# Hybrid block on one core: state-space stage rewritten, feed-forward bias product in three stacked parts, one wait split in two

### What is the reference?

```python
x = x + attention(layernorm(x))
x = x + ffn(layernorm(x))
x = x + state_space(layernorm(x))
x = x + ffn(layernorm(x))

# state_space: 4 heads of 64, state 128, convolution of 4 taps
zxbcdt = x @ W_in.T                         # z 256, xBC 512, dt 4
dt = softplus(zxbcdt[..., 768:] + dt_bias)
xBC = silu(causal_conv(xBC, conv_w) + conv_b)   # xs 256, Bm 128, Cm 128
decay = exp(dt * -exp(A_log))
h = h * decay + (dt * xs) (x) Bm            # step by step along the sequence
y = h . Cm + D * xs
y = y * silu(z); y = y * rsqrt(mean(y*y) + eps) * norm_w
out = y @ W_out.T

# ffn: one shared and 8 routed experts, all computed, top 2 weighted
h = silu(x @ w1a + b1a) * (x @ w1b + b1b)
out = sum_e share_e * (h_e @ w2_e + b2_e)
```

### What does the change do?

State-space stage:

- The four-tap convolution of the 256 x channels goes into the projection: per tile 12 float32r passes with weights `w_in * tap`, over input shifted by 0 to 3 columns, then one pass for the convolution bias, and 3 passes for z as before, now all in `rows_in`, tile by tile. Only the 256 channels of B and C are still convolved by VectorE, straight out of PSUM.
- The triangle of decays is made by a scan of VectorE over decays that a DMA has spread over all partitions through DRAM, in place of GpSimd's steps, two passes of TensorE and an exponential.
- `D * xs` is made by GpSimd (`xD`), and enters the sum through one product with the identity, in place of four products with `Ddiag`. The part of the state is added to `xD` by VectorE ahead of that product.
- The softplus chain runs once per sequence, not twice; the normalised rows are made by ScalarE, their low parts by GpSimd.
- The order is new: the transposes of `y` of tile n stand at the end of tile n on TensorE, and the gate of tile n on VectorE follows the next state and the taps.
- A loop turn holds two sequences; the first and the last three are written out.

Feed-forward stage: the bias product (9x128 by 9x512, float32) becomes one float32r product with K = 73 (high, low and high parts at partitions 0, 32 and 64); the gate chain gets three more small VectorE instructions, ScalarE one more copy of 128x512. The hidden product of the first half waits for the silu (`f_s`), only the second half for the weighting (`f_w`).

At the start, eight more scaled copies, eight transposes and four copies out of PSUM make the tap weights.

```diff
 # TensorE, feed-forward
             def hidden(g, p, par):
...
-                    reached(pe, s["f_w%d" % k], g * NX + p - 1)
...
                     for j in range(2):
+                        reached(pe, s["f_w" if j else "f_s"], g * NX + p - 1)
...
-                        pe.matmul(PS[:, 4, :], b2[:], cwT[:].rearrange("e t p -> e (t p)"), start=True, stop=False)
+                        pe.matmul(PS[:, 4, :], b2r[:], cw3[:], start=True, stop=False)
 # TensorE, state-space
+            def rows_in(b, t, par):
...
+                pe.matmul(PS[:, 2, 0:DI], ones_r[0:LOW + 1, :], cbx[:], start=True, stop=False)
+                for w in range(TAPS):
+                    c = slice(PADW - PAD + w + t * P, PADW - PAD + w + (t + 1) * P)
+                    mm3(pe, PS[:, 2, 0:DI], kx[:, 0, par, c], kx[:, 1, par, c], wth[:, w, :], wtl[:, w, :],
+                        start=False, stop=(w == PAD))
+                c = slice(PADW + t * P, PADW + (t + 1) * P)
+                mm3(pe, PS[:, 2, DI:2 * DI], kx[:, 0, par, c], kx[:, 1, par, c], wzh[:], wzl[:]).then_inc(s["m_xz"], 1)
...
+            def intra(b, t):
...
+                pe.matmul(PS[:, 5, 0:DI], ident, xD[:, t % 2, :], start=True, stop=False)
+                pe.wait_ge(s["m_mt"], n + 1)
+                pe.wait_ge(s["m_xdt"], n + 1)
+                for h in range(H):
+                    m = pe.matmul(PS[:, 5, h * HD:(h + 1) * HD], MT[:, h, :], xdt[:, t % 2, h, :], start=False, stop=(h == H - 1))
+                m.then_inc(s["m_ie"], 1)
...
+            def turn(n, t):
                 pe.wait_ge(s["m_y4"], n + 1)
+                reached(pe, s["m_x"], n)
...
+            def sequence(b, par, first):
...
+                    if t > 0:
+                        inter(b, t)
                     if not (first and t == 0):
                         leave(n - 1)
+                    if not last:
+                        if t == 0:
+                            rows_t2(b + 1, 0)
+                        if t == 1:
+                            steps(b + 1)
+                        if t == 4:
+                            sums(b + 1, 1 - par)
+                    if more and c == 0:
+                        project(nb, nh, 0, par if hf == 0 else 1 - par)
+                    if more and c == 2:
+                        project(nb, nh, 1, par if hf == 0 else 1 - par)
+                    if not (last and t == T - 1):
+                        rows_in(*follow(b, t, par))
+                    intra(b, t)
+                    if t < T - 1:
+                        state(b, t)
...
+                    if not (last and t == T - 1):
+                        front(*follow(b, t, par)[:2])
+                    turn(n, t)
 # VectorE, state-space
+            def tap(b, hf, k, w):
...
+                dve.scalar_tensor_tensor(bcv[:, hf, k, d:HS], PS[:, 0, 0:HS - d], cw[:, 2 + k, w:w + 1],
+                                         bcv[:, hf, k, d:HS], ALU.mult, ALU.add).then_inc(s["m_cn"], 1)
...
+                dve.tensor_tensor_scan(Lx, dB[:, par, t * H:(t + 1) * H, :].rearrange("p h t -> p (h t)"),
+                                       eye4[:].rearrange("p h t -> p (h t)"), 0.0, ALU.mult, ALU.add).then_inc(s["m_L"], 1)
...
+            def from_state(b, t, par):
+                n = b * T + t
+                dve.wait_ge(s["m_in"], b * (T - 1) + t)
+                dve.wait_ge(s["m_xD"], n + 1)
+                for h in range(H):
+                    e = slice(h * HD, (h + 1) * HD)
+                    m = dve.scalar_tensor_tensor(xD[:, t % 2, e], PS[:, 6, e], dec[:, par, 0, t, h:h + 1], xD[:, t % 2, e],
+                                                 ALU.mult, ALU.add)
+                m.then_inc(s["m_y1"], 1)
...
+            def gated(n, t):
+                dve.wait_ge(s["m_ie"], n + 1)
+                dve.wait_ge(s["m_zs"], n + 1)
...
+                dve.tensor_tensor(yb[:, t % 2, :], PS[:, 5, 0:DI], zs[:, t % 2, :], ALU.mult).then_inc(s["m_y4"], 1)
...
+            def sequence(b, par, first, turn_no):
...
+                    if more and c == 3:
+                        tap(nb, nh, 1, 2)
+                    if t > 0:
+                        from_state(b, t, par)
                     if not (first and t == 0):
                         mean_square(n - 1, (t - 1) % T)
+                    mixed(n)
+                    if t in (1, 2, 3) and not last:
+                        softplus(b + 1, 1 - par, (0, 6, 12)[t - 1], (2, 9, 15)[t - 1])
                     if not (first and t == 0):
                         leave(n - 1, (t - 1) % T)
+                    if t < T - 1:
+                        next_state(b, t)
+                    if t in (1, 2, 3) and not last:
+                        softplus(b + 1, 1 - par, (2, 9, 15)[t - 1], (6, 12, 17)[t - 1])
+                    if t in (5, 6) and not (isinstance(b, int) and b >= B - 2):
+                        norm_half(b + 2, t - 5)
+                    if more and c == 0:
+                        tap(nb, nh, 0, 0)
+                    if more and c == 1:
+                        tap(nb, nh, 0, 1)
+                        tap(nb, nh, 0, 2)
+                    if more and c == 2:
+                        tap(nb, nh, 1, 0)
+                        tap(nb, nh, 1, 1)
+                    gated(n, t)
+                    if not (last and t == T - 1):
+                        decay_scan(*follow(b, t, par), turn_no if not (t == T - 1 and par == 1) else turn_no + 1)
```

More of the change, by code:

```diff
@@ L3 @@
 from contextlib import ExitStack
-N_W = 15
-N_TPC = 8
-N_DVE = 11
+N_W = 19
+N_TPC = 12
+N_DVE = 14
 SPN = 15
@@ L135, in hybrid_block_kernel @@
         w2s = part(0, [NX, D])
+        wsc = part(0, [TAPS * 2, D])
         at[:] = [0, 0]
@@ L245, in slot_ahead, with follow, batches, taps_before @@
             return g, p, par, (par * NX + p) % 2
+        def follow(b, t, par):
+            return (b, t + 1, par) if t + 1 < T else (b + 1, 0, 1 - par)
+        def batches(eng, run):
+            run(0, 0, True)
+            with eng.Fori(0, (B - 4) // 2) as i:
+                run(2 * i + 1, 1, False)
+                run(2 * i + 2, 0, False)
+            for b in range(B - 3, B):
+                run(b, b % 2, False)
+        def taps_before(b, hf, k):
+            return b * 18 + hf * 6 + k * (3 + 3 * hf)
         def mm3(pe, dst, ah, al, bh, bl, start=True, stop=True):
@@ L286, in _ @@
                 shares_to_all(0, g, g % 2)
+            for b in range(B):
+                par = b % 2
+                sp_.wait_ge(s["m_dc"], b + 1)
+                reached(sp_, s["m_db%d" % par], 16 * (b // 2))
+                sp_.dma_start(d_dram[par], dT[:]).then_inc(s["m_dw"], 16)
+                sp_.wait_ge(s["m_dw"], 16 * (b + 1))
+                reached(sp_, s["m_L"], (b - 1) * T)
+                sp_.dma_start(dB[:, par].rearrange("p c t -> p (c t)"), d_dram[par].unsqueeze(0).broadcast_to([P, T * H * P])
+                              ).then_inc(s["m_db%d" % par], 16)
             for g in range(NG):
@@ L433, in sequence @@
                 if last:
                     root(b * T + T - 1, T - 1)
-            rows_power_half(0, 0)
-            rows_power_half(0, 1)
-            steps_of_a(0, 0, 0)
-            steps_of_a(0, 0, 1)
-            sequence(0, True, False)
-            with pool.Fori(1, B - 1) as b:
-                sequence(b, False, False)
-            sequence(B - 1, False, True)
+            for b in range(2):
+                for hf in range(2):
+                    rows_power(b, hf)
+            rows_lo_half(0, 0, 0)
@@ L612, in experts @@
+                rows_t(g0 + 0)
+                rows_high(g0 + 0, 0)
+                rows(g0 + 1)
+                rows_t(g0 + 1)
+                rows_high(g0 + 1, 1)
+                gate(g0 + 0)
+                silu(g0 + 0, -3, 0)
+                gate_t(g0 + 0)
+                gate(g0 + 1)
+                silu(g0 + 0, -2, 0)
+                high(g0 + 0, -1, 0)
+                silu(g0 + 0, -1, 0)
+                group(g0 + 0, 0, True, 2)
+                group(g0 + 1, 1, False, 2)
                 with act.Fori(1, NG // 2 - 1) as i:
-                    group(2 * i, 0, False, 2)
@@ L614, in experts, with rows_norm @@
-                    group(2 * i + 1, 1, False, 2)
-                group(NG - 2, 0, False, 1)
-                group(NG - 1, 1, False, 0)
+                    group(g0 + 2 * i, 0, False, 2)
+                    group(g0 + 2 * i + 1, 1, False, 2)
+                group(g0 + NG - 2, 0, False, 1)
+                group(g0 + NG - 1, 1, False, 0)
             experts(0)
-            def rows_both(b, hf):
-                h = slice(hf * HS, (hf + 1) * HS)
-                act.wait_ge(s["m_tr"], b * 2 + hf + 1)
-                act.activation(kh[:, h], PS[:, 1, :], ACT.Copy).then_inc(s["m_kh"], 1)
+            def rows_norm(b, hf):
+                q = b * 2 + hf
+                act.wait_ge(s["m_nm"], q + 1)
+                reached(act, s["m_tr"], q - 1)
```

(172 more changed lines are left out.)

893 lines of the change are left out of this document (451 added, 442 removed).

### Where does the old version spend its time?

One profiled execution on the slowest core, in us unless ns is written; L12 is line 12 of the kernel. 1 busy time (PEld: TensorE's weight loads), 2 busy tenths in 40 slices (PEclk: granted clock), 3 DMA queues, 4 the chain that ended last, 5 costly groups with the idle time before them and its releaser, 6 DMA issues.

```text
span 1710.8 us, 30213 instructions
## 1 busy us (share of the span) xinstructions
PE 1512.2 (88%) x8252; PEld 1236.8 (72%) x8252; DVE 1274.4 (74%) x3565; ACT 988.4 (58%) x1813; POOL 844.3 (49%) x796
## 2 busy tenths in 40 slices
PE   4999999889999999969887888788877999999998
PEld 3888888857777777747676777677666677777776
DVE  4677767567777777668889888888885677777775
ACT  2555555456666666655556655665563566666665
POOL 0301010035555555536656666676673465555554
PEclk9999999979999999968889989998997899999999
DMA  5000000021223212200000000000000233322232
GB/s 159 1 1 0 0 0 0 1 99 61 89 99 99 85 64 98 100 1 1 1 1 1 1 0 1 1 1 1 0 1 12 96 106 111 111 84 89 105 111 68
DMA packets 40407, 79.49 MB, mean 46 GB/s; under 512 B 3937, under 2 KB 23558, under 8 KB 40326
## 3 DMA queue, kind: packets, MB, share of 16 engines
q1 hardware_dynamic: 36284, 76.30, 12.9%
q10 hardware_dynamic: 4042, 2.33, 0.5%
HBM read 73.89 MB, written 4.72 MB: 46 GB/s over the span
## 4 chain that ended last, share of the span: by engine, by line
PE 52%; DVE 21%; issue 13%; ACT 10%; DVEq 2%; DMA 1%; ACTq 1%; POOL 1%; SPq 0%; POOLq 0%
PE PS L249 11%; PE PS L251 10%; PE PS L250 10%; PE PS L780 6%; DVE AF L1495 3%; PE PS L792 3%; ACT AF L560 2%; DVE AF L1340 2%; PE PS L1031 2%; PE PS L1030 2%; DVE PS L1325 2%; ACT AF L528 2%; DVE fst L1245 1%; PE PS L827 1%; DVE fnm L1258 1%
## 5 line engine op out<-in xcount | busy, mean ns | idle before, releaser
L353 POOL TENSOR_TENSOR kl<-AF,kh 128x512 fp32r<-128x512 f32 x288 | 370.6, 1287 | 324.2 <-ACT kh L569 303.2
L1325 DVE SCALAR_TENSOR_TENSOR PS<-PS,b1n,AF 128x512 f32<-128x512 f32 x256 | 194.1, 758 | 140.7 <-ACT AF L560 138.9
L560 ACT ACTIVATE AF<-PS,b1n 128x512 f32<-128x512 f32 x288 | 196.8, 683 | 134.0 <-PE PS L251 130.5
L249 PE MATMUL PS<-AR,w1h 128*128 128x512 f32 x576 | 235.9, 410 | 34.6 <-DVE AF L1340 34.3
L569 ACT ACTIVATE kh<-AF 128x512 fp32r<-128x512 f32 x288 | 181.4, 630 | 87.6 <-PE PS L251 80.3
L251 PE MATMUL PS<-AR,w1l 128*128 128x512 f32 x576 | 229.4, 398 | 0.0
L250 PE MATMUL PS<-AR,w1h 128*128 128x512 f32 x576 | 228.1, 396 | 0.0
L1340 DVE TENSOR_TENSOR AF<-PS,AF 128x512 f32<-128x512 f32 x256 | 177.1, 692 | 14.3 <-DMA AF<-cw_rows 2.6
L1495 DVE SCALAR_TENSOR_TENSOR AF<-AF,cw 128x512 f32<-128x512 f32 x192 | 171.3, 892 | 15.7 <-ACT AF L642 13.8
L249 PEld LDWEIGHTS PS<-AR,w1h 128*128 128x128 f32 x576 | 109.8, 191 | 83.3 <-DVE AF L1340 59.9
L249 PE MATMUL PS<-kh,w2h 128*128 128x512 f32 x288 | 125.3, 435 | 3.5 <-POOL kl L353 3.3
(11 more groups left out here) (246 smaller groups left out, 3655.1 us busy)
## 6 DMA issues: line engine op xcount, KB each, us to landing
AF<-cw_rows SPq DMA_DIRECT2D x128, 512.0 KB, 5.4
X<-in_L_attn_a_Q_dram SPq DMA_DIRECT2D x8, 512.0 KB, 3.7
out_dram<-X SPq DMA_DIRECT2D x16, 256.0 KB, 2.3
AF<-in_L_ffn_rw_dram ACTq DMA_DIRECT2D x1, 1024.0 KB
AF<-in_L_ffn_rw_dram ACTq DMA_DIRECT2D x1, 512.0 KB
cw_rows<-cwT SPq DMA_DIRECT2D x32, 16.0 KB
AF<-in_L_attn_b_W_in_dram ACTq DMA_DIRECT2D x1, 384.0 KB
mk<-in_masks_dram SPq DMA_DIRECT2D x1, 256.0 KB, 3.3
```

What stands on the lines that cost most here:

```text
L249: pe.matmul(dst, ah, bh, start=start, stop=False)
L353: pool.tensor_tensor(gl[:, o, :], gw[:, p % 3, :], fp(gh[:, o, :]), ALU.subtract).then_inc(s["f_lo%d" % k], 1)
L560: act.activation(sil[:, o, :], PS[:, 2 * o, :], ACT.Silu, bias=b1[:, ORD[p], 0:1]).then_inc(s["f_s%d" % k], 1)
L1325: m = dve.scalar_tensor_tensor(gw[:, 0, :] if p == 0 else h, h, b1[:, ORD[p], 1:2], sil[:, o, :], ALU.add, ALU.mult)
```

### What were the times without the change?

| | |
|---|---|
| median of three runs | 1706.52 us (1705.22 to 1709.84) |
| the profiled execution | 1713.05 us, span 1710.8 us |
| busy, share of the span | PE 88%, DVE 74%, ACT 58%, POOL 49% |
| chain that ended last, by engine | PE 52%, DVE 21%, issue 13%, ACT 10% |
| hidden products of the experts, first pass (L249, `w1h`): idle of PE before them | 34.6 us, 34.3 of it ended by DVE's weighting (L1340) |
| DVE product in float32, PSUM source, 128x512 (L1325) | 758 ns |
| granted TensorE clock, mean | 0.947 of full speed |

### Did it help?

New time over old: 1.1058, so slower.

The kernel became slower: 1888.36 us median of 4 runs (1886.62 to 1889.68) against 1707.72 us (1705.22 to 1709.84). The ratio is 1.1058, 95% interval 1.1039 to 1.1077. The forecast was 1671 us.

What follows compares the result with a forecast made beforehand. The prediction took TensorE to lead in feed-forward and a serial TensorE-VectorE loop to set the state-space tile. From 1706 us: feed-forward -35, start +5, state-space -5, giving 1671 us, range 1615 to 1712.

Steps and rivals of the forecast that it cites:

- Three short VectorE steps have room: Feed-forward stages: the three added small VectorE steps, like one more ScalarE copy, fit in without adding time; stages 35 us shorter.
- The saving on the bias product: Feed-forward stages: the float32r bias product saves TensorE about 0.8 us in each of 32 groups, 26 us.
- The split wait: Feed-forward stages: three hidden-product passes (0.7 us) start before the weighting is done; 10 of 34 us idle on TensorE counted.
- The state-space mechanism: State-space stage: the new order is serial, VectorE and TensorE waiting for each other; 8.2 to 8.7 us per tile, stage -5 us.
- TensorE's stretch: State-space stage: TensorE's time from the transposes of y to the state product, put at 5.3 to 5.8 us per tile.
- VectorE's tail: State-space stage: VectorE's part of the serial loop, from next state to gate, put at 2.6 us, with hops 2.9.
- the ring: State-space stage: the serial loop of transposes, state product, next state and gate, put at 8.2 to 8.7 us per tile.
- The way to the other side: State-space stage: loop of 9.3 us per tile as TensorE's clock falls, stage +50 us, kernel about 1726 us; chance of slower 0.17.
- The estimate of VectorE's work: State-space stage: fewer taps and a cheaper gate, against an added scan, bring VectorE from 7.3 to 6.2 us per tile.
- The start: Start of the kernel: making the new tap weights adds about 5 us.

### Why was the prediction wrong?

- **The main cause of the slowdown is two orders of issue, one in each kind of stage.** In the feed-forward stages it is the place of the last gate step on VectorE (the gate steps make the shares of the experts), in the state-space stage the place of the next state. With three gate steps issued at a place and not two, so that the last one comes earlier, the changed kernel took 1789.1 us, not 1888.4. With VectorE's next state moved behind the taps (its part of the convolution) it took 1749.8. With both it took 1647.8, 3.8% below the kernel before (1711.2, timed beside it). Neither edit adds or removes an instruction.
- **"Three short VectorE steps have room" was the step that failed outright.** I forecast 35 us less for the feed-forward stages; they took 91 more. The prediction put the steps at nothing and did not follow where the last one would be issued. Eight steps of the chain, two at a place and two places per expert slot, ended ahead of the third slot's product. With 11 steps the last one fell behind that product, in a cycle of VectorE, ScalarE and TensorE. TensorE stood still 4.1 us in each group (57.0 us in 14 groups). Moving the chain ahead again took 50.9 and 50.3 us from the two stages, so the place was needed for the loss.
- **The place alone isn't the whole size.** Holding back the last step of the kernel before cost 20.7 and 19.5 us per stage, about 40% of that, with TensorE standing still 2.3 us per group. In the changed kernel the late step also took 1.2 us and not 0.2, and ScalarE waited 3.0 us and not 1.8 ahead of the silu that frees it. These are read from the traces; they weren't varied one by one.
- **The saving on the bias product was real on TensorE and did not reach the end.** I counted 26 us for it. From its start to the next pass the product shrank from 1.05 to 0.24 us. But with the chain well placed and both halves of the hidden product waiting for the weighting again, as before the change, the stages were 6 us each longer than before: 12 us lost over both, in place of 26 gained. In the first of them TensorE was busy for 10 us less and idle for 16 us more; in 340 us of it its wait for VectorE's weighting grew from 14.3 to 27.6 us. TensorE was busy 389 of 420 us and I read that as the limit. Which of the added work costs this is not shown: the three VectorE steps, the second ScalarE copy and the wider transposes weren't taken out one by one. One suspect is ScalarE's wait for the normalisation, 1.8 us per group before and 3.3 with three steps at a place. An attempt to shorten it lengthened it to 3.9 us (50.2 us in 13 groups) and cost 8.5 us per stage. So its link to the loss is seen in the waits, and its removal stays untried.
- **The split wait was right in sign and under-sized.** I counted 10 us; putting it back cost about 20 us over both stages.
- **The state-space mechanism was right, two terms of its sum were not.** I said that the new order is serial, TensorE's stretch (5.3 to 5.8 us, from the transposes of y to the end of the state product) plus VectorE's tail (2.6, with hops 2.9), and took these 8.2 to 8.7 us for each of the 64 tiles: 5 us less for the stage. The stage took 642 us, 102 more than that sum (it was 564 before, not 545: my window missed its end).
- **The first of the two terms is TensorE's stretch, the second what lies outside the ring.** The tail was right, 2.6 us on average with its hops, and the stretch was not: it took 7.3. Only the shortest stretches, without passes for the projection of B and C, took 5.7; 29 of 55 have these passes and take 6.4 or more, and at the low clock a stretch took up to 8.8 and once 10.1. With that the turns are 9.47 us on average. This is about 64 us of the 102. The other term: 45.5 us of the stage lie outside the 63 turns; the 8.5 us per tile of the stage before had such a share in them, and the sum for the new order left it out. Less the one turn that 63 are short of 64, this is the rest. A turn of 8.63 us, as I found one, meets the sum by luck: it has a stretch of 7.0 and a tail of 1.6. The way to the other side, at 9.3 us per tile by a falling clock, had the right direction and too small a chance. The mean clock of the whole stage fell little, from 0.88 to 0.86.
- **That ring and not the work made the stage long.** With VectorE's next state issued after softplus, statistics and taps, which fill the time in which it otherwise waits for the state product, the stage took 505 us for the same passes. Of the 137 us, 84 are TensorE's idle time (147 to 63 us) and 53 are its busy time, at a clock of 0.95 instead of 0.86.
- **The estimate of VectorE's work was right in sign and too careful.** VectorE fell from 7.4 to 5.6 us per tile (I said from 7.3 to 6.2), with the scan at 1.26 us (1.1) and the taps at 0.74 (0.76). Well ordered, the new state-space stage is worth 56 us (564 to 508 us in the kernel with both edits). The start cost 6.4 us (5).

### What carries over to other kernels?

A step added to a paced chain must be followed to the place where its last part is issued, not only weighed by its duration: 0.2 us of work behind the wrong wait held TensorE for 4 us. When the output of a stage is moved from the next tile to the end of its own, write down the ring of the two engines, each in program order, and put all that doesn't belong to the ring where the engine would wait anyway. Price such a ring over all kinds of tiles, those with extra passes too, and at the clock that the gaps will leave; and add what lies outside the ring, 45 us of 642 here.

### What did the runs show of the hardware?

- **Small VectorE instructions inside SBUF lasted until GpSimd's 128x512 subtraction ended.** The last gate step of the changed kernel (128x32, both inputs in SBUF) started 0.10 us after GpSimd's 1.26 us subtraction and ended 0.04 us after it, at 1.20 us; in 30 of its 32 executions it lasted until GpSimd's end, and the other two took 0.19 us with GpSimd idle. A copy of 128x64 took 1.25 us in the same way, ending 0.04 us after GpSimd. A step of 128x32 with an operand in PSUM took 0.18 us beside the same subtraction (29 times, in the kernel before with its last step held back). The Trainium skill, "SBUF — State Buffer", section "SBUF: two separate sides", says that the port pair which the two engines share is an exclusive lock, held for the whole instruction; on VectorE's side it names instructions in a two-port mode and, against a GpSimd instruction that reads SBUF, those with two inputs in SBUF. The trace agrees beside the subtraction, with these numbers. It shows no such block beside another GpSimd instruction, its power of 128x4 (1.01 us in the profile): there the same gate step took 0.19 us, 27 times with three steps at a place.
- **Closing gaps went with a higher clock, but the gaps don't fix it.** In the state-space stage the mean granted clock was 0.88 before, 0.86 after the change (147 us idle in 642) and 0.95 with the gaps closed (63 us in 505). Held low it is the 1.2 GHz level and otherwise 2.4: the passes of the x projection followed each other at 0.21 us around 1101 us and at 0.12 us around 1112 us. Of the gain of the moved next state, 53 us are a shorter busy time of TensorE for the same passes. But in one execution of the kernel with the split wait undone the same stage, unchanged and again 147 us idle, had 0.83 and took 661.5 us. What made that difference stays open.
